# A graph network on Trainium2: edge attributes summed as three exact bf16 pieces instead of in fp32

### What does this kernel compute?

```python
# 3125 nodes x 128, 103125 directed edges sorted by dst, edge_attr (103125, 16) fp32, 5 layers
h = relu(layernorm(x))
for l in range(5):
    edge_emb = edge_attr @ ew.T + eb
    agg_x = segment_sum(h[src], dst, n) + h
    agg_e = segment_sum(edge_emb, dst, n) + eb
    z = concatenate([agg_x, agg_e], axis=1) @ w1.T + b1      # 256 wide
    z = relu(batchnorm_over_nodes(z))
    h = z @ w2.T + b2
    if l < 4: h = relu(h)
out = x + h
```

### Which lines change?

The attributes are loaded in 19 parts of 44 tiles, transposed on the host so that the tile index runs fastest, into 5 slots. For each part ScalarE copies fp32 to bf16 (the high piece), VectorE subtracts it from the fp32 values in place, ScalarE copies the remainder to bf16 (the middle piece), and VectorE subtracts again into bf16 (the low piece). A tile's stationary side is now 51 bf16 columns, and its one-hots are bf16, in 4 slots instead of 2. Step i is done beside strip i + 10, none ahead of strip 0; 190 instead of 45 warming matmuls stand there. The three pieces are added up by the constant matrix of the stacking matmul.

```diff
-DST_SLOTS = 2
+DST_SLOTS = 4
-LEAD = 6
-ATTR_PARTS = ((0, 2), (2, 4), (4, 9), (9, 16), (16, 25))
+SPLIT = 3
+PART_STEPS = 4
+PART_ROWS = PART_STEPS // 2
+ROW_RUN = 2 * RUN
+ROW_LEN = ROW_RUN * REC
+PARTS = -(-STEPS // PART_STEPS)
+PART_SLOTS = 5
+PART_AT, RESIDUE_AT, STEPS_AT, MAKE_AHEAD = 2, 2, 8, 3
-WARM_START, WARM_TAIL = 45, 4
+WARM_START, WARM_TAIL = 190, 4
-PICK_AT, OV_KEYS_AT, CHECK_AT = 32, 45, 74
+PICK_AT, OV_KEYS_AT, CHECK_AT = 32, 45, 84
 def step_strip(i):
-    return max(i - LEAD, 0)
+    return i + PART_AT + STEPS_AT
+def part_strip(n):
+    return PART_AT + PART_STEPS * n
...
+                    def load_part(n):
+                        if n >= PARTS:
+                            return
+                        if n >= PART_SLOTS:
+                            sp.wait_ge(s_low, n - PART_SLOTS + 1)
+                        at = n * PART_ROWS * ROW_LEN
+                        sp.dma_start(raw(n), attr_rows[:, at:at + PART_ROWS * ROW_LEN].rearrange(
+                            "p (k x) -> p k x", k=PART_ROWS)).then_inc(s_raw[n % PART_SLOTS], 16)
...
-                        V.tensor_tensor(dst_oh[:, i % DST_SLOTS, :].rearrange("p (q w) -> p q w", q=RUN),
-                                        iota_d.unsqueeze(1).to_broadcast([P, RUN, DW]),
-                                        rel_d[:, k, t:t + RUN].unsqueeze(2).to_broadcast([P, RUN, DW]),
-                                        ALU.is_equal).then_inc(s_doh, 1)
+                        equal(dst_oh[:, i % DST_SLOTS, :], iota_d, rel_d[:, k, t:t + RUN, :], DW, RUN).then_inc(s_doh, 1)
+                    def less_high(n):
+                        dve.wait_ge(s_high, n + 1)
+                        V.tensor_tensor(raw(n), raw(n), split_part(n, 0), ALU.subtract).then_inc(s_res, 1)
+                    def low_pieces(n):
+                        dve.wait_ge(s_mid, n + 1)
+                        V.tensor_tensor(split_part(n, 2), raw(n), split_part(n, 1), ALU.subtract).then_inc(s_low, 1)
...
                     for u in range(STRIPS):          # VectorE
...
-                        if u + LEAD < STEPS:
-                            dst_one_hots(u + LEAD)
+                        for i in range(MAKE_AHEAD, STEPS):
+                            if u == step_strip(i - MAKE_AHEAD):
+                                dst_one_hots(i)
+                        for n in range(PARTS):
+                            if u == part_strip(n) + 1:
+                                less_high(n)
+                            if u == part_strip(n) + RESIDUE_AT + 1:
+                                low_pieces(n)
...
-                                last = nc.tensor.matmul(att_ps[c % 2][0:REC, a - c * CW:b - c * CW],
-                                                        attr_i[:, k, t * REC:(t + 1) * REC],
+                                last = nc.tensor.matmul(att_ps[c % 2][0:SPLIT * REC, a - c * CW:b - c * CW],
+                                                        split_tile(i, q),
                                                         dst_oh[:, i % DST_SLOTS, q * DW + a - c0:q * DW + b - c0],
                                                         start=opens, stop=True, skip_group_check=True)
...
-                    for i in range(LEAD):            # TensorE, ahead of strip 0
-                        attr_step(i)
                     transposes(0)
...
+                    def high_pieces(n):              # ScalarE
+                        act.wait_ge(s_raw[n % PART_SLOTS], landed(n))
+                        if n >= PART_SLOTS:
+                            act.wait_ge(s_step, PART_STEPS * (n - PART_SLOTS + 1))
+                        nc.scalar.activation(split_part(n, 0), raw(n), ACT.Copy).then_inc(s_high, 1)
+                    def middle_pieces(n):
+                        act.wait_ge(s_res, n + 1)
+                        nc.scalar.activation(split_part(n, 1), raw(n), ACT.Copy).then_inc(s_mid, 1)
...
+                        for n in range(PARTS):
+                            if u == part_strip(n):
+                                high_pieces(n)
+                            if u == part_strip(n) + RESIDUE_AT:
+                                middle_pieces(n)
                         n = strip_at(u)
                         act.wait_ge(s_cnt, n + 1)
                         nc.scalar.activation(out_view(u), bank_view(n % CNT_BANKS), ACT.Copy).then_inc(s_ev, 1)
```

More of the change, by code:

```diff
@@ L196, in agg0_steps, with gin_program @@
     return [(j // NODE_TILES, j % NODE_TILES) for j in range(n) if AGG0_AT + j * AGG0_SPAN // n == u]
-def gin_program(nc, x, first, dst_lin, pair_lin, order, dst_win, src, dst, attr, consts, wpack, mpack, out, rest_dram, starts, picks):
+def gin_program(nc, x, first, dst_lin, pair_lin, order, dst_win, src, dst, attr, attr_rows, consts, wpack, mpack, out, rest_dram, starts, picks):
     assert COLS % CHUNKS == 0 and CW % SC == 0 and CHUNKS % 2 == 1 and UNITS % 2 == 1
@@ L347, in gin_program @@
             ab0, ub0 = a_oh[0][:, 0:8].bitcast(F32), a_oh[0][:, 8:12].bitcast(F32)
-            sums = agg0[0:REC, 0:CW]
             at = CW
-            dst_oh = agg0[:, at:at + DST_SLOTS * RUN * DW].rearrange("p (b x) -> p b x", b=DST_SLOTS)
-            at += DST_SLOTS * RUN * DW
+            dst_oh = agg0[:, at:at + DST_SLOTS * RUN * DW // 2].bitcast(BF16).rearrange("p (b x) -> p b x", b=DST_SLOTS)
+            at += DST_SLOTS * RUN * DW // 2
+            iota_d = agg0[:, at:at + DW // 2].bitcast(BF16)
+            at = 3 * CW
             piece = agg0[0:SK, at:at + CW // 2].bitcast(BF16)
             at += CW // 2
-            iota_d = agg0[:, at:at + DW]
-            assert at + DW <= 4 * CW and LO_AT >= 5 * CW
+            sums = agg0[0:SPLIT * REC, at:at + CW]
+            assert CW + DST_SLOTS * RUN * DW // 2 + DW // 2 <= 3 * CW and at + CW <= LO_AT and LO_AT >= 5 * CW
             at = LO_AT + PAIR * SG * P // 2
@@ L372, in gin_program @@
             ov_pair, ov_hi, ov_rel = spare(3, 0, 2 * n_ov, words), spare(4, 0, n_ov, words), spare(4, n_ov, n_ov)
-            ov_lo = adj[0:CHUNKS, SPARE_ROWS - 1, ATTR_AT:ATTR_AT + n_ov]
-            ov_a = adj[0:CHUNKS, SPARE_ROWS - 1, ATTR_AT + n_ov:ATTR_AT + 2 * n_ov]
+            ov_lo = adj[0:CHUNKS, SPARE_ROW + 2, ATTR_AT + 2 * n_gr:ATTR_AT + 2 * n_gr + n_ov]
+            ov_a = adj[0:CHUNKS, SPARE_ROW + 2, ATTR_AT + 2 * n_gr + n_ov:ATTR_AT + 2 * n_gr + 2 * n_ov]
             assert OV == 2 and 3 * n_gr <= ROW_TILES * REC and 2 * n_ov <= ROW_TILES * REC
+            assert n_gr + n_ov <= ROW_TILES * REC and SPARE_ROW + 5 <= NODE_TILES
             s0 = STAGE // 2
@@ L410, in squares, with part_rows, raw, split_part @@
                 return adj[:, 21 + k // 8, STAGE + k % 8 * D:STAGE + (k % 8 + 1) * D]
-            rel_d = wordsf[:, :, DST_AT // 2:DST_AT // 2 + ROW_TILES]
+            rel_d = adj[:, :, DST_AT:DST_AT + 2 * ROW_TILES].rearrange("p k (t n) -> p k t n", n=2)
             tab = wordsf[:, :, TAB_AT // 2:TAB_AT // 2 + ROW_TILES]
             x_st = wordsf[:, :, X_AT // 2:X_AT // 2 + D]
-            attr_i = wordsf[:, :, ATTR_AT // 2:ATTR_AT // 2 + ROW_TILES * REC]
+            split = adj[:, 0:RAW_ROW, ATTR_AT:ATTR_AT + SPLIT * ROW_LEN].rearrange("p k (s x) -> p k s x", s=SPLIT)
+            assert ATTR_AT + SPLIT * ROW_LEN <= COLS and 2 * ROW_LEN <= SPLIT * ROW_LEN
+            def part_rows(n):
+                return slice(n % PART_SLOTS * PART_ROWS, (n % PART_SLOTS + 1) * PART_ROWS)
+            def raw(n):
+                r = part_rows(n)
+                return wordsf[:, RAW_ROW + r.start:RAW_ROW + r.stop, o0:o0 + ROW_LEN]
+            def split_part(n, s):
+                return split[:, part_rows(n), s, :]
+            def split_tile(i, q):
+                j = i % PART_STEPS
+                t = j % 2 * RUN + q
+                return split[:, part_rows(i // PART_STEPS).start + j // 2, :, :].rearrange(
+                    "p s (r t) -> p (s r) t", t=ROW_RUN)[:, :, t]
             ln_sum, ln_minus, ln_sq, ln_sd, ln_inv, ln_rstd, ln_shift = (tab[:, :, n] for n in range(7))
             def order_st(h):
[L418 to L421, removed]
+                return words[:, SPARE_ROW + h, o0:o0 + ORDER // 2 + 1]
+            moved = [words[:, SPARE_ROW + 2 + h, o0:o0 + ORDER // 2] for h in range(2)]
+            beyond = adj[:, SPARE_ROW + 4, ATTR_AT:ATTR_AT + TILES].rearrange("p (k t) -> p k t", k=NODE_TILES)
+            assert ORDER // 2 + 1 <= ROW_TILES * REC and ATTR_AT + TILES <= COLS
             s_first = sem("firsts_loaded")
@@ L446, in gin_program @@
             s_minus = sem("ln_minus_mean")
-            s_attr = [sem(f"attr_rows{m}_loaded") for m in range(len(ATTR_PARTS))]
+            s_raw = [sem(f"attr_slot{m}_loaded") for m in range(PART_SLOTS)]
+            s_high = sem("attr_high_pieces")
+            s_res = sem("attr_less_high")
+            s_mid = sem("attr_middle_pieces")
+            s_low = sem("attr_low_pieces")
             s_x = sem("x_loaded")
```

(90 more changed lines are left out.)

34 lines of the change are left out of this document (17 added, 17 removed).

### Where does the old version spend its time?

How to read it: one execution, slowest core, us unless ns; L and a number is a source line. 1 busy time by engine, 2 the same in 40 slices (tenths; PEclk the granted TensorE clock), 3 DMA queues, 4 the chain that set the end, 5 groups by cost and what they waited for, 6 DMA issues and landing times.

```text
span 632.5 us, 13074 instructions
## 1 busy us (share of the span) xinstructions
PE 594.6 (94%) x5565; PEld 368.8 (58%) x5565; DVE 330.2 (52%) x688; ACT 252.7 (40%) x552; POOL 64.8 (10%) x68
## 2 busy tenths in 40 slices
PE   6789798989999989999999999999999999999996
PEld 5677687755566644744447644448544458444456
DVE  6999989979999946612214521116411118201124
ACT  0378967757666615502114311116111117011223
POOL 5650115411100000000000000000000000000004
PEclk9899999999999999999999999999999999999999
DMA  4990000000000000100000100000100000100024
GB/s 149 326 298 7 3 4 29 7 5 5 5 5 1 6 4 3 34 1 1 1 1 2 34 1 1 1 1 2 35 1 1 1 1 1 34 2 1 1 60 145
DMA packets 13321, 19.23 MB, mean 30 GB/s; under 512 B 2263, under 2 KB 7397, under 8 KB 13251
## 3 DMA queue, kind: packets, MB, share of 16 engines
q1 hardware_dynamic: 12099, 16.00, 8.3%
q0 software_dynamic: 1152, 2.20, 1.4%
HBM read 16.26 MB, written 1.60 MB: 28 GB/s over the span
## 4 chain that ended last, share of the span: by engine, by line
PE 57%; DMA 1%; DVE 1%; POOL 1%; ACT 1%; issue 0%; POOLq 0%; SPq 0%; DVEq 0%
PE bank L1399 41%; PE bank L1460 7%; PE bank L1435 6%; PE bank L1430 2%; DMA h_pieces<-x 1%; POOL h_pieces L1591 1%; DVE bn_stats L1615 1%; ACT h L1533 1%; PE bank L257 0%; DVE bn_small L1621 0%; PE bank L283 0%; ACT bn_small L1529 0%; POOLq L1354 0%; SPq L1373 0%; DVE bn_small L1626 0%
## 5 line engine op out<-in xcount | busy, mean ns | idle before, releaser
L1399 PE MATMUL bank<-adj,h_pieces 128*128 128x504 bf16 (+1 forms) x1372 | 263.5, 351 | 0.0
L1399 PEld LDWEIGHTS bank<-adj,h_pieces 128*128 128x128 f16 x1372 | 123.0, 97 | 141.4 <-issue 10.2
L1615 DVE BATCH_NORM_STATS2 bn_stats<-bank 128x6 f32<-128x504 f32 (+1 forms) x70 | 42.7, 627 | 221.1 <-PE bank L1435 220.6
L1002 ACT ACTIVATE adj<-bank 128x450 bf16<-128x450 f32 x175 | 95.0, 549 | 56.8 <-PE bank L860 53.6
L1514 ACT ACTIVATE h<-bank 128x504 f32<-128x504 f32 (+1 forms) x28 | 15.2, 544 | 226.5 <-PE bank L1399 226.5
L488 DVE TENSOR_TENSOR h<-iota_lo,h 128x1536 bf16<-128x1536 bf16 (+2 forms) x95 | 86.8, 914 | 10.0 <-PE bank L860 7.7
L494 PE MATMUL bank<-adj,h_pieces 128*128 128x450 bf16 x343 | 82.6, 352 | 1.1 <-POOL adj L625 1.1
L883 PE MATMUL bank<-h,adj 128*17 128x40 f32 (+11 forms) x1752 | 75.8, 202 | 7.7 <-DVE h L669 5.5
L852 PE MATMUL bank<-h 128*128 128x75 bf16 x1064 | 68.1, 199 | 15.7 <-DVE h L488 14.4
L852 PEld LDWEIGHTS bank<-h 128*128 128x128 bf16 x1064 | 55.0, 98 | 44.5 <-DVE h L488 22.9
L883 PEld LDWEIGHTS bank<-h,adj 128*17 128x17 f32 x1752 | 65.7, 101 | 12.7 <-DVE h L669 10.3
(11 more groups left out here) (163 smaller groups left out, 383.2 us busy)
## 6 DMA issues: line engine op xcount, KB each, us to landing
adj<-attr SPq DMA_DIRECT2D x1, 2524.5 KB
adj<-attr SPq DMA_DIRECT2D x1, 1963.5 KB, 14.7
weights<-wpack SPq DMA_DIRECT2D x5, 323.0 KB, 2.9
out<-h SPq DMA_DIRECT2D x6, 256.0 KB
adj<-attr SPq DMA_DIRECT2D x1, 1402.5 KB, 5.9
adj<-attr SPq DMA_DIRECT2D x2, 561.0 KB, 5.2
h<-mpack SPq DMA_DIRECT2D x5, 179.0 KB, 2.3
adj<-order SPq DMA_DIRECT2D x2, 202.0 KB, 2.5
```

The source lines that it names most:

```text
L1002: nc.scalar.activation(out_view(u), bank_view(n % CNT_BANKS), ACT.Copy).then_inc(s_ev, 1)
L1399: last = nc.tensor.matmul(agg_ps[b][:, 0:w], hp[:, k, s, :], adj[:, k, c * LW:c * LW + w], start=(k == 0 and s == 0), stop=stop and s == p ...
L1615: V.bn_stats(stats[:, h, ds(c * 6, 6)], w1_bank(c, h)).then_inc(st_done, 1)
```

### How long did it take before?

| | |
|---|---|
| median of 3 runs | 633.62 us |
| span of the profiled execution | 632.5 us |
| TensorE busy | 594.6 us (94%) |
| VectorE busy | 330.2 us (52%) |
| ScalarE busy | 252.7 us (40%) |
| GpSimd busy | 64.8 us (10%) |
| last strip copied out | 223.3 us |

### What did the forecast say?

The prediction took VectorE to set the pace from 20 to about 127 us. It summed 14 (VectorE) + 3 (waits for ScalarE) + 6 (later strips) - 12 (idle time, lighter start), about 11 us slower: 644 us, range 632 to 656.

### Faster or slower?

Change in run time: +13.7%.

The changed kernel takes 721.33 us (median of 4 runs, 720.99 to 721.94), the kernel before 633.38 us beside it. The ratio is 1.1375, with a 95% interval of 1.1352 to 1.1398, so 88 us are lost. The profiled span grew from 632.5 to 719.8 us, by 87.3 us.

A forecast was written before the change was run, and what follows sets the result against it.

The forecast's parts named there:

- One bf16 pass at the same 43 ns: First-stage attribute products on TensorE: 1,752 fp32 records holding 75.8 us become half as many at 43 ns, about 40 us.
- TensorE does not bind: From 20 to about 127 us VectorE sets the pace, so the 35 us freed on TensorE fall where it has slack.
- Some 3 us of waits will show: ScalarE's 38 added copies take about 30 us; VectorE waits for it twice a part, so some 3 us show.
- VectorE's and ScalarE's own terms: VectorE: one-hots give back 21 us, subtractions cost about 35, net 14 more; ScalarE: 38 copies, about 30 us.
- The forecast's own two forms: VectorE instructions on 256 fp32 values at 473 ns and 440 at 687 ns, giving about 1.1 ns a value.
- The two terms without a working: Steps reaching ten strips further add 6 us; VectorE's idle time and a less crowded start take off 12 us together.

### Why was the prediction wrong?

It forecast 644 us in a range of 632 to 656, and slower, at 0.76. The direction came, the size did not: 721.33 us, 88 us more instead of 11. The main cause is the stride of the stationary columns, which doubled the weight loads that the forecast had counted as cheap: with neighbouring columns alone the kernel took 679.91 us, 41 us less.

**"One bf16 pass at the same 43 ns".** This is the step that failed. The forecast let the attribute products halve, from 1,752 fp32 passes at 43 ns to 876 bf16 ones at the same price, 40 us in all. They took 101.6 us, 116 ns each, more than the two fp32 passes of a tile (87 ns). The diff had the reason in it: the 51 stationary values of a tile are read with the tile index running fastest, so 44 bytes apart. A weight load of them takes 106 ns; with 51 neighbouring values instead and nothing else changed it takes 53 ns, and the kernel 679.91 us. **That stride is the main cause: 41 of the 88 us.** It worked in two ways: by the loads' own time, and by a clock that stayed low beside them (below). The Trainium skill, page "SBUF — State Buffer", section "Door 1: The DMA port swizzle", has a rule for this: SBUF is read in lines of 16 bytes, and an access pattern that gets fewer than two elements from each line pays for it. Here every element lies in a line of its own, and the trace agrees: 106 against 53 ns a load. The Trainium skill, page "TensorE: Matmul & The Clock Gate", section "LDWEIGHTS (loading the stationary operand)", prices a load by its columns at P / 1.2, an estimate of 42 ns for 51. Neighbouring columns took 53 ns at 1.2 GHz and 33 ns at 2.4 GHz, on either side of it; the strided ones took 106 ns, and there the measurement decides.

**"TensorE does not bind".** The forecast took VectorE to set the pace and TensorE, at 16 to 18 us of 20, to have slack. Between the windows that it named lay one of the kernel before in which TensorE was the busier of the two (18.64 against 18.25 us):

```profile
80.00:100.00 20.00, 18.64 (x420) 16.26 (x420) 18.25 (x32) 13.91 (x32) 6.23 (x3) 0.96 0.03 6
```

It also took no account of the clock. From 20 to about 238 us it was granted 1.2 GHz instead of 2.4, and the products whose shape is unchanged (counts, identity and first layer) cost TensorE 30 us more than before. Filling the idle start with matmuls, so that the clock was still 1.00 when the first edge step began, changed nothing (721.20 us; the clock fell within 1.5 us of that step's start, some 1.1 us after an idle gap of 2.7 us, so what made it fall is open). The strided loads last as long at either clock: eleven took 1.18 us, begun at 1.00 or wholly at 0.50. Nor does a busy TensorE suffice: with VectorE allowed three strips ahead it was busy 19 to 20 of 20 us at 1.2 GHz from 40 us on, and the clock rose only at about 211 us, 4 us past the start of the last attribute product. The Trainium skill, page "TensorE: Matmul & The Clock Gate", section "What's actually happening", ties the granted clock to how busy the engine has been; these windows do not agree if busy is what the profile calls busy.

With neighbouring columns the clock also stayed low, up to 168 us, while TensorE was busy for 12 to 15 of 20 us, but it rose about 4 us after the first layer's products had joined the loop (164.2 us). With strided ones it stayed at half beside the same products from 183 to 230 us, with TensorE busy throughout. The strips in which both kinds of product run took 46.6 us with strided columns and 26.9 with neighbouring ones: 20 of the stride's 41 us. Part of these is the clock's, by an estimate 9 us, as the first layer's products fell from 93.1 to 83.9 us of TensorE.

**"Some 3 us of waits will show".** The forecast counted VectorE's waits for ScalarE (1.4 us in the changed kernel) and missed those for TensorE. In the new order VectorE may be only one strip ahead, while it makes its big one-hots for two strips at once; it waited 57.3 us for attribute products, and TensorE in turn 38.5 us for one-hots. Letting VectorE go three strips ahead, with the same four slots, gave 24 us alone (697.72 us) and 20 us on top of neighbouring columns (660.13 us for both).

**VectorE's and ScalarE's own terms were about right.** One-hots in bf16 took 403 ns (forecast about 400), a subtraction 930 ns (0.9 to 1.0 us), a copy 824 ns (about 0.8). (The forecast's own two forms, carried on to 748 values, give about 1.05 us and not 0.9 to 1.0.) VectorE's busy time rose by 19 us (349.3 against 330.2; forecast 14). Letting most of the splitting instructions touch 44 of their 748 values, on top of neighbouring columns and the longer lead, gave some 18 us more: 644.40 us.

**The two terms without a working.** The forecast added 6 us for steps that reach into later strips, which no row gives, and by a wrong count: the last step moved from strip 67 to strip 83, by sixteen strips and not ten. It took off 12 us for idle time of VectorE and a lighter start. Of these the windows before give 8 as idle time, and it was not filled: VectorE is now busy 13 to 16 of 20 us. No run here isolates the rest.

**The sum as measured.** Of 88 us, neighbouring columns and the longer lead together give back 61 or 62. The work of the split gives another 18, with each kernel set against the kernel before of its own chip (26.1 us over it, then 8.2). The remaining 8 us (644.40 - 636.16) go with a clock that is still low for 115 us; that they are the clock's was not shown. Twelve more matmuls a strip did make the clock rise for stretches, yet the kernel with them took 15 us longer (675.21 against 660.13 us), with 55.3 us of TensorE for the added matmuls. So the price of the low clock in the whole stage stays open, and so does its full share in the 41 us of the stride, with which the clock also came back 70 us earlier. These kernels ran once each; the kernel before took 633.05 to 636.16 us over all its executions, and the differences that carry the argument are 13 us and more.

### What carries over to other kernels?

When an operand gets a new layout, read how each engine walks it: a layout that makes the splitting instructions run along a row can leave the stationary side of every matmul strided, and 876 small products pay for it. Where many small matmuls are cheapened, price them by their weight load, and look at the granted clock of the stretch: here it stood at half from 20 to 238 us, and matmuls that nobody had touched took 30 us more. And when slots are added and the lead changed in one step, count the strips that one engine may be ahead of the other: here four slots with a lead of one strip cost 20 to 24 us against the same four with a lead of three.

### What did the runs show of the hardware?

- A load of 51 bf16 columns takes 106 ns at a stride of 44 bytes and 53 ns with neighbouring columns, both at a granted clock of 0.50. Where the clock was 1.00, the strided load took the same and the one with neighbouring columns 33 ns.
- With VectorE three strips ahead the granted clock stayed at 0.50 from 40 to 207 us although TensorE was busy in 19 to 20 of every 20 us; twelve strided products were 1.40 us of a strip's 1.87 at 102 us.
- Beside the first layer's products the granted clock rose to 1.00 some 2 to 4 us after they began in the kernels with neighbouring columns (from 147.1 and from 164.2 us). In those with strided columns it stayed at 0.50, with TensorE busy throughout, until the strided loads ended (207.3 and 229.7 us), and rose 4 and 8 us later.
- 128 x 748 values in fp32, less bf16, took VectorE 930 ns, whether the result was fp32 or bf16, so the bf16 result bought nothing.
